# Fourteen periods of the last phase under the last attention iteration, its first rows loaded an iteration earlier, the last group's heads loaded apart

**Trace summary.** How to read it: one execution, slowest core, us unless ns; L and a number is a source line. 1 busy time by engine, 2 the same in 40 slices (tenths; PEclk the granted TensorE clock), 3 DMA queues, 4 the chain that set the end, 5 groups by cost and what they waited for, 6 DMA issues and landing times.

```text
span 1780.5 us, 39694 instructions
## 1 busy us (share of the span) xinstructions
PE 1632.9 (92%) x16319; PEld 618.9 (35%) x16319; DVE 1525.9 (86%) x1819; ACT 1368.7 (77%) x2618; POOL 324.3 (18%) x371
## 2 busy tenths in 40 slices
PE   6999989999999999999999999999999999699964
PEld 4455443333333333333333333333333333234442
DVE  4677769999999989899999999999999999267877
ACT  2233349898888888888989898989888888488842
POOL 5333300111111111111010101010111111224442
PEclk9999999999999999999999999999999999799886
DMA  3443310101010111111111111010101010455442
GB/s 111 136 136 120 108 61 16 48 17 47 17 47 26 39 32 32 33 32 32 32 42 37 34 32 44 20 48 17 48 17 47 17 47 14 144 152 164 119 149 71
DMA packets 102991, 106.12 MB, mean 60 GB/s; under 512 B 19608, under 2 KB 86428, under 8 KB 102812
## 3 DMA queue, kind: packets, MB, share of 16 engines
q1 hardware_dynamic: 102812, 103.60, 19.4%
HBM read 60.56 MB, written 42.47 MB: 58 GB/s over the span
## 4 chain that ended last, share of the span: by engine, by line
PE 39%; DVE 34%; ACT 8%; issue 2%; DMA 1%; SPq 1%; POOL 0%; POOLq 0%; ACTq 0%; DVEq 0%
DVE pmax L400 29%; PE psum L1037 16%; PE psum L1017 10%; PE psum L308 6%; ACT prob L1199 6%; PE psum L322 2%; PE psum L327 2%; DVE pblk L400 2%; PE psum L1074 2%; DMA out<-V 1%; DVE V L1343 1%; ACT L1199 1%; ACT L1171 1%; DMA f_x<-in_L_attn_x 1%; PE psum L1098 0%
## 5 line engine op out<-in xcount | busy, mean ns | idle before, releaser
L1199 ACT ACTIVATE prob<-psum 128x512 f32<-128x512 f32 (+1 forms) x2304 | 1193.8, 573 | 178.0 <-PE psum L1017 146.5
L400 DVE TENSOR_REDUCE pmax<-psum 128x2 f32<-128x1024 f32 (+1 forms) x960 | 1107.0, 1214 | 70.6 <-PE psum L308 33.5
L1037 PE MATMUL psum<-prob,V 128*32 128x256 f32 x8704 | 697.3, 393 | 0.0
L1017 PE MATMUL psum<-Q,K 50*128 50x512 f16 (+3 forms) x2560 | 434.4, 351 | 41.7 <-ACT prob L1199 34.7
L1238 POOL TENSOR_SCALAR_AFFINE_SELECT prob<-prob 128x512 f32<-128x512 f32 x256 | 159.4, 634 | 1181.5 <-ACT prob L1199 1181.4
L308 PE MATMUL psum<-K,Q 48*128 48x512 f16 x1536 | 293.3, 385 | 17.5 <-DVE pmax L400 17.5
L1037 PEld LDWEIGHTS psum<-prob,V 128*32 128x32 f32 x8704 | 171.9, 108 | 280.4 <-issue 217.1
L1017 PEld LDWEIGHTS psum<-Q,K 50*128 50x128 f16 x2560 | 119.1, 93 | 259.4 <-ACT prob L1199 208.6
L308 PEld LDWEIGHTS psum<-K,Q 48*128 48x128 f16 x1536 | 71.0, 92 | 311.8 <-DVE pmax L400 170.4
L400 DVE TENSOR_REDUCE pblk<-psum 128x8 f32<-128x1024 f32 x128 | 152.3, 1215 | 2.3 <-PE psum L327 1.3
L327 PE MATMUL psum<-K,Q 48*128 48x512 f16 (+3 forms) x1024 | 126.2, 299 | 0.0
(11 more groups left out here) (106 smaller groups left out, 737.4 us busy)
## 6 DMA issues: line engine op xcount, KB each, us to landing
f_x<-in_L_attn_x SPq DMA_DIRECT2D x32, 512.0 KB, 3.7
unnormalised<-ust SPq DMA_DIRECT2D x64, 256.0 KB, 3.1
q_parts<-part SPq DMA_DIRECT2D x64, 128.0 KB
k_parts<-part SPq DMA_DIRECT2D x64, 128.0 KB
Q<-q_parts SPq DMA_DIRECT2D x128, 64.0 KB, 2.4
K<-k_parts SPq DMA_DIRECT2D x128, 64.0 KB, 2.0
f_us<-unnormalised SPq DMA_DIRECT2D x32, 256.0 KB
f_rs<-inverse_sums SPq DMA_DIRECT2D x32, 256.0 KB
```

What stands on the lines that cost most here:

```text
L400: nc.vector.tensor_reduce(to, of, axis=AX.X, op=ALU.max).then_inc(M.mx_free, 1)
L1017: m = nc.tensor.matmul(PS[:, SB + (i + half) % RING, at:at + n], K[it % 2][rows, pair, kb * P:(kb + 1) * P], Q[it % 2][rows, pair, (c + 1) ...
L1037: m = nc.tensor.matmul(PS[32 * h:32 * h + 32, UB, to:to + n], V[:, it // NG * NT + kb, col:col + 32], prob[(it * NSTEP + k) % PRING][:, h, ...
L1199: nc.scalar.activation(prob[g % PRING][:, h, 0:n], PS[:, SB + i % RING, 0:n], ACT.Exp, scale=by).then_inc(exp_done, 1)
```

**Timings so far.**

| | before |
|---|---|
| time, median of 3 runs | 1781.94 us (1778.69 to 1784.92) |
| profiled execution: its time, its span | 1783.09 us, 1780.5 us |
| mean granted TensorE clock, share of full | 0.974 |
| busy: PE, DVE, ACT, POOL | 1632.9, 1525.9, 1368.7, 324.3 us |
| 1520 to 1560 us: PE, DVE, ACT busy; clock | 23.8, 7.2, 16.1 us of 40; 0.74 |
| 1600 to 1640 us: PE, DVE, ACT busy; clock | 36.6, 32.3, 36.3 us of 40; 1.00 |
| 1720 to 1740 us: PE, DVE, ACT busy; clock | 10.8, 10.6, 2.4 us of 20; 0.67 |

**Computes.**

```python
def block(x, Wq, Wk, Wv, Wo, bo, rhs):          # x: 4 x 2048 x 256, float32
    h = layernorm(x)                            # no gain, no bias, eps 1e-5
    q, k, v = (split_heads(h @ W) for W in (Wq, Wk, Wv))
    w = softmax(where(causal, q @ k.T * 16**-0.5, -inf))
    x = x + merge_heads(w @ v) @ Wo + bo
    h = layernorm(x)
    s = max(absmax(h, axis=2), 1e-12) / 127     # one scale for each row
    t = max(absmax(rhs, axis=0), 1e-12) / 127   # one scale for each column
    hq, rq = clip(round(h / s), -127, 127), clip(round(rhs / t), -127, 127)
    return x + (hq @ rq) * s * t
```

**Change tried.**

- The first four chunks' rows are loaded during iteration 13 and not in iteration 14; the bias is prepared an iteration earlier.
- The 36 steps of the last iteration carry 14 periods (UNDER) and not 12, the units spread over the steps by a fraction; seven periods come behind.
- For the last four chunks everything but the last group's four heads is loaded with the rest (2 more transfers for each chunk bring those heads once their inverses are stored). The last iteration's sums are inverted in four pieces and not in three.
- From chunk 11 (ADDED) VectorE adds the residual, and GpSimd does so for those before; GpSimd's products and residuals change their thirds of a period. Behind the iteration TensorE and ScalarE take their units in another order, and VectorE takes the integer product's results first.
- Small statistics buffers move into the memory that the values leave.

```diff
--- before.py
+++ after.py
@@ -429,20 +429,41 @@
 ORDER = list(range(NC - NCH)) + list(reversed(range(NC - NCH, NC)))
-UNITS, DELAY = 6, 3
-UNDER = 2 * NSTEP // UNITS
+UNITS, DELAY, UNDER = 6, 3, 14
 PERIODS = NC + DELAY + 2
+ADDED = 11
+INSIDE, BEHIND = (0, 1, 2, 3, 4, 5), (1, 5, 0, 2, 3, 4)
+def units_at(half):
+    first, last = (n * UNDER * UNITS // (2 * NSTEP) for n in (half, half + 1))
+    return [(n // UNITS, n % UNITS) for n in range(first, last)]
+def load_heads(sp, F, u_d, r_d, j, o, first, heads):
+    s, b, c = j % 4, ORDER[j] // NCH, ORDER[j] % NCH
+    rows = slice(first * DH, (first + heads) * DH)
+    src = slice(b * H + o * (P // DH) + first, b * H + o * (P // DH) + first + heads)
+    sp.dma_start(F.us[s][rows, o, :], u_d[src, 0:DH, c * CH:(c + 1) * CH]).then_inc(F.x_in[s], 16)
+    inverses = r_d[src, c * CH:(c + 1) * CH].unsqueeze(1).to_broadcast([heads, DH, CH])
+    sp.dma_start(F.rs[s][rows, o, :], inverses).then_inc(F.x_in[s], 16)
 def load_last_phase(sp, F, x_t, u_d, r_d, j):
-    s, b, c = j % 4, ORDER[j] // NCH, ORDER[j] % NCH
     for o in range(KC):
-        heads = slice(b * H + o * (P // DH), b * H + (o + 1) * (P // DH))
-        sp.dma_start(F.us[s][:, o, :], u_d[heads, 0:DH, c * CH:(c + 1) * CH]).then_inc(F.x_in[s], 16)
-        src = r_d[heads, c * CH:(c + 1) * CH].unsqueeze(1).to_broadcast([P // DH, DH, CH])
-        sp.dma_start(F.rs[s][:, o, :], src).then_inc(F.x_in[s], 16)
-    sp.dma_start(F.xs[s][:], x_t[ORDER[j] * CH:(ORDER[j] + 1) * CH, :]
-                 .rearrange("(t p) d -> p t d", p=P)).then_inc(F.x_in[s], 16)
+        load_heads(sp, F, u_d, r_d, j, o, 0, P // DH - (G if o + 1 == KC and j >= NC - NCH else 0))
+    sp.dma_start(F.xs[j % 4][:], x_t[ORDER[j] * CH:(ORDER[j] + 1) * CH, :]
+                 .rearrange("(t p) d -> p t d", p=P)).then_inc(F.x_in[j % 4], 16)
+def loaded(F, j):
+    return 16 * (F.LOADS * (j // 4 + 1) + (2 if j >= NC - NCH else 0))
 def constants(nc, identf, identb, identh, maskid, mask, eps):
...
@@ -873,12 +894,13 @@
         z_ready = sem("f_z_ready")
         z_taken = sem("f_z_taken")
         yo_ready = sem("f_yo_ready")
+        yo_added = sem("f_yo_added")
         out_done = [sem(f"f_out_done{s}") for s in range(2)]
-        lsums_in = sem("f_lsums_in")
+        lsums_in = [sem(f"f_lsums_in{s}") for s in range(2)]
         linv_ready = sem("f_linv_ready")
         lr_stored = sem("f_lr_stored")
-        PIECES = [(3 * CH, CH), (2 * CH, CH), (0, 2 * CH)]
+        PIECES = [((NCH - 1 - i) * CH, CH) for i in range(NCH)]
         YB, TB, ZB = M.MB, M.MB + 2, M.MB + 2
         def piece_of(i):
@@ -938,21 +960,19 @@
                         inverses_from(it - 1)
                     if ci == 1:
                         max_rows(sp, Q, M, it + 1)
-                    if ci == 2 and it == ITS - 2:
+                    if it == ITS - 3:
+                        load_last_phase(sp, F, x_t, u_d, r_d, ci)
+                    if it == ITS - 2 and ci == 0:
                         sp.wait_ge(bo_parts, 8)
                         sp.dma_start(F.bo3[:], bo_row[:].rearrange("o p h n -> o p (h n)")).then_inc(bo3_in, 16)
-                        sp.wait_ge(r_stored, (ITS - 2) * 16)
-                        for j in range(4):
-                            load_last_phase(sp, F, x_t, u_d, r_d, j)
                 sums_to(it)
             def last_sums(i):
                 cols, n, at = piece_of(i)
-                for ci in ((0,), (1,), (2, 3))[i]:
-                    sp.wait_ge(u_stored[ci % 2], (ITS - 1) * 32 + 16 * (ci // 2 + 1))
+                sp.wait_ge(u_stored[i % 2], (ITS - 1) * 32 + 16 * (i // 2 + 1))
                 sp.dma_start(lsums[:, at], u_d[(ITS - 1) * G:, DH, cols].rearrange("h (a n) -> h a n", n=n)
-                             ).then_inc(lsums_in, 16)
+                             ).then_inc(lsums_in[i % 2], 16)
             def last_inverses(i):
                 cols, n, at = piece_of(i)
@@ -966,41 +986,38 @@
                 load_last_phase(sp, F, x_t, u_d, r_d, j)
             def store(j):
-                sp.wait_ge(yo_ready, j + 1)
+                sp.wait_ge(*((yo_ready, j + 1) if j < ADDED else (yo_added, j - ADDED + 1)))
                 sp.dma_start(out_t[ORDER[j] * CH:(ORDER[j] + 1) * CH, :].rearrange("(t p) d -> p t d", p=P),
                              tmp[j % 2][:]).then_inc(out_done[j % 2], 16)
+            def last_group(i):
+                sp.wait_ge(lr_stored, 16 * (i + 1))
+                load_heads(sp, F, u_d, r_d, NC - NCH + i, KC - 1, P // DH - G, G)
             for p in range(1, PERIODS):
-                if 4 <= p + 3 < NC - NCH:
+                if p == 4:
+                    inverses_from(ITS - 2)
+                if 4 <= p + 3 < NC:
+                    if p + 3 == NC - NCH:
+                        sp.wait_ge(r_stored, (ITS - 1) * 16)
                     load(p + 3)
-                if p == 6:
-                    store_results(ITS - 1, 0)
-                    inverses_from(ITS - 2)
-                if p == 7:
-                    last_sums(0)
-                if p == 8:
-                    last_inverses(0)
-                if p == 9:
-                    sp.wait_ge(r_stored, (ITS - 1) * 16)
-                    sp.wait_ge(lr_stored, 16)
-                    load(NC - NCH)
-                if p == 10:
-                    store_results(ITS - 1, 1)
-                    last_sums(1)
-                if p == 11:
-                    last_inverses(1)
-                    sp.wait_ge(lr_stored, 32)
-                    load(NC - NCH + 1)
-                if p == 12:
-                    store_results(ITS - 1, 2)
-                    store_results(ITS - 1, 3)
-                    last_sums(2)
-                    last_inverses(2)
-                    sp.wait_ge(lr_stored, 48)
-                    load(NC - NCH + 2)
-                    load(NC - NCH + 3)
+                if p in (9, 12):
+                    last_inverses(p // 12)
+                if p in (10, 12):
+                    last_group(p // 12)
                 if 0 <= p - DELAY - 1 < NC:
                     store(p - DELAY - 1)
+                if p in (8, 11):
+                    store_results(ITS - 1, p // 11)
+                    last_sums(p // 11)
+                if p == 13:
+                    for i in (2, 3):
+                        store_results(ITS - 1, i)
+                        last_sums(i)
+                    for i in (2, 3):
+                        last_inverses(i)
+                        last_group(i)
             for s in range(2):
                 sp.wait_ge(out_done[s], NC // 2 * 16)
...
@@ -1116 @@
-                    if it + 1 == ITS and k in (0, 3):
-                        ffn_weight(k // 3)
+                    if it + 1 == ITS and k in (0, 2):
+                        ffn_weight(k // 2)
@@ -1126,7 +1143,8 @@
                             if g >= LAG and slot // 2 < len(VALUES[(g - LAG) % NSTEP]):
                                 values((g - LAG) // NSTEP, (g - LAG) % NSTEP, slot // 2)
                             if it + 1 == ITS:
-                                unit((2 * k + slot // 2) // UNITS, (2 * k + slot // 2) % UNITS)
+                                for p, u in units_at(2 * k + slot // 2):
+                                    unit(p, u)
                             continue
                         if k == 0 and slot == 0:
                             pe.wait_ge(mrows_in, (it + 1) * MROWS)
@@ -1135,7 +1153,7 @@
                 for block in range(len(VALUES[k])):
                     values(ITS - 1, k, block)
             for p in range(UNDER, PERIODS):
-                for u in range(UNITS):
+                for u in BEHIND:
                     unit(p, u)
         @block.scalar
...
@@ -1199,16 +1217,17 @@
                         nc.scalar.activation(prob[g % PRING][:, h, 0:n], PS[:, SB + i % RING, 0:n],
                                              ACT.Exp, scale=by).then_inc(exp_done, 1)
                         if h % 2 == 1 and it + 1 == ITS:
-                            unit((2 * k + h // 2) // UNITS, (2 * k + h // 2) % UNITS)
+                            for p, u in units_at(2 * k + h // 2):
+                                unit(p, u)
             take(ITS - 1, NCH - 1)
             for p in range(UNDER, PERIODS):
-                for u in range(UNITS):
+                for u in (0, 1, 3, 2):
                     unit(p, u)
         @block.gpsimd
         def _(pool):
             def divide(j):
-                pool.wait_ge(x_in[j % 4], (j // 4 + 1) * XLOADS)
+                pool.wait_ge(x_in[j % 4], loaded(F, j))
                 if j >= 2:
                     pool.wait_ge(y_ready, j - 1)
                 nc.gpsimd.tensor_tensor(oT[j % 2][:], us[j % 4][:], rs[j % 4][:], ALU.mult).then_inc(oT_ready, 1)
@@ -1218,9 +1237,13 @@
                 nc.gpsimd.tensor_tensor(tmp[j % 2][:], tmp[j % 2][:], x1[j % 4][:], ALU.add).then_inc(yo_ready, 1)
             def unit(p, third):
```

(61 more changed lines are left out.)

**Forecast.** Bounds: TensorE's stop at the start, ScalarE and TensorE in turn inside, late rows behind. Staging near 1700 us, 18 us to chunk 14's addition at 1718, then 40 less 3, gave span 1755; predicted 1758 us, range 1746 to 1772.

**After the run.** Change in run time: -0.18%.

| | before | after |
|---|---|---|
| time, median of 20 runs each | 1779.85 us | 1777.67 us |
| ratio after / before, 95% interval | | 0.9982 (0.9974 to 0.9990) |
| profiled execution: its time, its span | 1783.09, 1780.5 us | 1777.6, 1775.8 us |
| mean granted TensorE clock | 0.974 | 0.978 |
| last results of attention staged (end of ScalarE's copy) | 1702.6 us | 1720.0 us |

The account below looks back on a forecast made before the run.

Parts of the forecast that it names:

- The stop at the start: Start of the last iteration: TensorE's 14.0 us wait for GpSimd's first product falls to about 2, so about 12 us go.
- The cost of two more periods inside attention: Inside the last iteration: ScalarE's table loads, scalings, copy and root add near 6 us a period, 12 us in all.
- The end of attention: Last iteration: attention's last results are staged about 3 us earlier, near 1700 instead of 1702.6 us.
- the clock: Start of the last iteration: a higher TensorE clock there gives 3 us.
- its way to the other side: Last iteration: periods still take 12.7 us, projections of chunks 12 and 13 hold up attention 6 us each; ends near 1786.
- From the last staging to chunk 14's addition: Behind the iteration: fetch, reciprocal, store, load, product and projection take 18 us instead of 38; DVE adds at 1718.
- From there to the end: Chunk 14's addition to the end: 40 us before; residuals on DVE, free of GpSimd's interference, save some 3 us.

**Why the prediction was wrong.**

The prediction was 1758 us, in a range of 1746 to 1772, and the kernel takes 1777.67 us, 2 us less than before (1779.85), with a ratio of 0.9982 (0.9974 to 0.9990).

The main cause: the last iteration's own results have to travel through DRAM before its last four chunks can use them, the change put this travel late in the fixed order of the one queue that carries it, behind bulk loads and behind stores that wait for a finished chunk, and two of those chunks' projections and reciprocals stand inside attention, whose engines work in program order. Issuing these transfers ahead of the other loads and stores of their period, with nothing else changed, took the kernel from 1777.7 to 1762.8 us. Giving the two chunks another batch's heads, which are long in DRAM, so that nothing waits for that travel (their rows are then wrong), took it to 1762.75 us.

- The stop at the start. Forecast: 14.0 us of TensorE's idling become about 2, as the first rows are loaded an iteration earlier. Right: 2.33 us are left, and the first chunk's addition of x comes 14.6 us sooner. With this part alone the kernel took 1768.54 us, 11 to 12 us less than before. The granted clock from 1520 to 1560 us was 0.74 of full speed, a mix of the 1.2 and 2.4 GHz levels after TensorE had stood still for 14 us; it is 1.00, the 2.4 GHz level throughout, after a stop of 2.3 us.
- The cost of two more periods inside attention. Forecast: 6 us each, 12 in all, from ScalarE's extra operations. Too small. With the first rows loaded early and twelve periods, without the rest of the change, the last results were staged at 1686.0 us; with the whole change but with heads that need not wait for fresh inverses they were staged at 1704.0, 18.0 us later, which includes a stop of TensorE of 5.2 us. With the last iteration's own transfers issued first, fourteen periods staged them at 1705.8 us and twelve at 1685.7, 20.1 us apart. The first periods, which no late head can touch, say the same: from chunk 0's addition to chunk 7's they are (1622.7 - 1539.5) / 7 = 11.9 us long with the whole change and (1627.9 - 1541.2) / 7 = 12.4 with the early load alone, and 14 x 11.9 is 18 us more than 12 x 12.4. So two more periods cost 18 to 20 us, 9 to 10 each. What the engines do in a period beyond the operations counted was not taken apart.
- The end of attention. Forecast: last results staged near 1700 us, which put the wait for the late heads at nothing. This step failed: they are staged at 1720.0 us, before it was 1702.6. The forecast was 1702.6, less 12 for the stop, less 3 for the clock, plus 12 for two periods. Measured, the early load gave 16.6 in place of 15, the two periods and the rest cost 18.0 in place of 12, and the travel of the last iteration's own results 16.0 in place of 0: 1702.6 - 16.6 + 18.0 + 16.0 = 1720.0. Between the additions of chunks 7 and 13 pass 99.9 us in place of 6 x 11.9 = 71. The profile names the waits: VectorE 6.4 and 3.8 us for sums, TensorE 8.0 us for the product of chunk 13, and TensorE 9.8 us for VectorE. The clock was 0.83 and 0.81 in the windows 1640 to 1660 and 1680 to 1700 us, again a mix of the two levels, after stops of TensorE of 4.7 and 4.2 us. The first results lay staged from 1610.8 to 1630.2 us before the queue sent them, where the kernel before had 3.8 us, and were 8.3 us under way. The prediction had this as its way to the other side, with 6 us for each of the two chunks and a stop that "ends near 1786"; it should have been the main case, since the diff's queue order could be read against the iteration's steps.
- From the last staging to chunk 14's addition. Forecast 18 us, measured 1741.6 - 1720.0 = 21.6 us, where it was 38 us. Right within 4 us. But it is not loading the last group's heads apart that shortens this stretch by itself: with the heads apart, their transfers issued first and twelve periods it is 43.6 us (1729.3 - 1685.7), as chunks 12 and 13 then stand behind attention too. It takes the fourteen periods, and the 16 us that they and the loading apart gain here go for the 17 us by which attention ends later.
- From there to the end. Forecast 37 us, measured 1775.8 - 1741.6 = 34.2 us, before 39.9 us. The gain of 5.7 us was put at 3. VectorE's second step to integers takes 0.69 us there in place of 2.72, as GpSimd no longer adds a residual beside it. Before, GpSimd and VectorE, and after, VectorE:

```profile
1745.26 2.72 POOL L1218 TENSOR_TENSOR V<-V 128x1024 f32<-128x1024 f32 x1 [8.47 <-DVE V L1352]
...
1745.81 2.72 DVE L1343 TENSOR_SCALAR V<-V 128x1024 bf16<-128x1024 f32 x1
...
1745.32 0.69 DVE L1369 TENSOR_SCALAR V<-V 128x1024 bf16<-128x1024 f32 x1
```

The Trainium skill, page "SBUF — State Buffer", section "SBUF: two separate sides", says that VectorE and GpSimd share a port pair which one of them holds for a whole instruction; the 0.69 and 2.72 us agree with that.

The sum closes: forecast span 1755, plus 20.0 for the end of attention, plus 3.6, less 2.8, is 1775.8 us.

That fourteen periods are too much work for the engines is refuted as the main cause: with the same fourteen periods and the other order of issue the kernel is 15 us faster. But the work is not hidden either. With the last iteration's own transfers first, fourteen periods took 1762.82 us and twelve 1765.56, with ratios whose intervals overlap (0.9868 to 0.9915 and 0.9885 to 0.9927): the two more periods made attention 20.1 us longer and what follows it 21.8 us shorter. With the early load alone the kernel already took 1768.54 us, so only some 6 us of the gain of the fastest kernel come from all the rest. In the changed order twelve periods took 1783.05 us, more than the 1777.67 of fourteen: the second results then lay staged for 33 us, VectorE and ScalarE waited 5.7 and 5.2 us for the handoff inside attention, and GpSimd 9.2 us behind it.

Why a small transfer is under way so long: the same 8 KB store of inverses let the queue go on after 2.0 us (1724.15 to 1726.16) with no bulk load just ahead and after 8.6 us (1687.16 to 1695.81) right behind 1.3 MB of loads. The Trainium skill, page "DMA: Bandwidth & Descriptors", section "Queues, rings and completion order", says that each DMA engine consumes a ring's descriptors in ring order; the two durations agree with it. When only the order of issue was changed, the first two results were sent 7.5 and 0.0 us after staging in place of 19.4 and 7.9, while they were under way for 7.7 and 5.4 us in place of 8.3 and 5.1, and the inverses of chunk 13 for 5.9 in place of 8.6. So the traces put the greater part of the 15 us down to the earlier issue. No run separates the two, and whether a second queue for the small transfers would do the same was not tried.

**What to carry to other kernels.**

Before more consumer work is moved under a producer, follow the handoff between them through its queue in program order: for each hop, when its data are ready, what the queue waits for before it, and how many bytes were issued just ahead. Small transfers that others wait for go ahead of bulk prefetches, and not behind a store that waits for another engine's later work. Price a unit of work that is moved under a busy stage by a run that moves it without the handoff, and not by the operations of one engine: here two periods were put at 12 us and cost 18 to 20. A gain at the start of a stage is safe only if the next thing that its engines wait for also comes earlier; date a few recurring operations in both traces to see where a gain is given back, those of the producer (here the staging of attention's results) as well as those of the consumer (the addition of x of each chunk).

**What the runs showed of the hardware.**

An 8 KB store let the transfer that waited for it go out 2.0 us after its own issue on a quiet queue (1724.15 to 1726.16 us) and 8.6 us after it right behind 1.3 MB of loads (1687.16 to 1695.81). A 256 KB store took 2.6 us on a quiet queue (1721.01 to 1723.58), 4.0 us with a 512 KB store issued 1.4 us ahead of it (1716.48 to 1720.44), and 8.3 us with a 512 KB store 0.4 us ahead and 1.5 MB of loads in the 7 us before that (1630.19 to 1638.48). VectorE's 128x1024 step from float32 to bf16 took 0.69 us alone and 2.7 us beside a running GpSimd operation.
